# Softmax row sums taken from exponentials of the first scores pass, and K's moves and high parts put on GpSimd

## What was changed

- TensorE's products with ones, GpSimd's sums of the two key halves for them (`pts`), and DVE's reciprocals and divisions are gone.
- In the scores half of a turn ScalarE exponentiates each head's scores in PSUM, in place, with the negated maximum as bias and with the sum of each row as a second output (`exp_sums`: two instructions a head); after eight heads it takes the logarithm of the sums. DVE subtracts that from the negated maximum, and the result takes the place of the maximum in the rows of Q. The scale of the scores is now multiplied into Q when it leaves PSUM.
- A bank of the scores comes free after ScalarE's exponentials, where it came free after DVE's maximum; all 16 heads use four banks in turn.
- The normalised output's high part is taken by ScalarE straight from PSUM, its low part by DVE.
- K's moves to the stacked tile and the high parts of x, ctx and phi/g go to GpSimd in the steady turns, the layer norm's scaling to DVE; of the four moves of Q in a turn's second half ScalarE keeps two and DVE takes two.
- The transposes of the normalised context move from the scores half to head 12 of the first half.
- The last sample's output product runs in halves instead of group by group.

The diff, cut to these parts:

```diff
-        SB = [(DB + ST)[n % 4] if n < 10 else ST[n % 2] for n in range(H)]
+        SB = [(ST + DB)[n % 4] for n in range(H)]
...
 # GpSimd
+            def x_high(s):
+                after(pool, x_in, s, 16)
+                after(pool, Q_full, s, 0)
+                pool.tensor_tensor(xs[:, 0, :], xin[:, :, :].rearrange("p k n -> p (k n)"),
+                                   zero[:, :].to_broadcast([P, KC * N]), ALU.add).then_inc(xH_done[0], 1)
...
+                def k_move(half, j):
+                    after(pool, ST_full, nb, 8 * half - 8)
+                    after(pool, KH_done, nb, half + 1)
...
+                    n = 8 * half + 2 * j
+                    pool.tensor_tensor(kst[0:DH, n:n + 2, :], ks[DH * j:DH * j + DH, 0, 2 * half:2 * half + 2, :].bitcast(F32),
+                                       zero[DH * j:DH * j + DH, :].unsqueeze(1).to_broadcast([DH, 2, C]),
+                                       ALU.add).then_inc(k_moved[half][0], 1)
...
-                    for k in range(H):
-
-                        after(pool, exp_done, cb, k + 1)
-                        if k % 4 == 0:
-                            after(pool, PV_full, cb, k // 4)
-                        pool.tensor_tensor(pts[:, k % 4, :], pt[:, k % 8, 0:C], pt[:, k % 8, C:2 * C],
-                                           ALU.add).then_inc(pts_done[0], 1)
...
+                    if pb is not None:
+                        make_rstd(pb)
+                    for half in range(2):
+                        for j in range(4):
+                            k_move(half, j)
+                    after(pool, k_moved[1], nb, 4)
                 if pb is not None:
-                    make_rstd(pb)
+                    x_high(pb)
+                    x_low(pb)
+                    c_high(pb)
                     c_low(pb)
...
+                    phi_g_parts(pb)
 # ScalarE
+                def exp_sums(n):
+                    after(act, max_done, nb, n + 1)
+                    for t in range(2):
+                        half_bank = SB[n][:, t * C:(t + 1) * C]
+                        last = act.activation(half_bank, half_bank, ACT.Exp, bias=nmx[:, t, n:n + 1],
+                                              accum_out=esum[:, t, n:n + 1])
+                    last.then_inc(sum_done[0], 1)
+
+                def log_sums(half):
+                    after(act, sum_done, nb, 8 * half + 8)
+                    after(act, nlse_done, nb, half)
+                    act.activation(lsum[:, :, 8 * half:8 * half + 8], esum[:, :, 8 * half:8 * half + 8],
+                                   ACT.Ln).then_inc(ln_done[0], 1)
+
+                def out_high(i):
+                    after(act, O_full, cb, 0)
+                    after(act, PV_full, cb, 2 * i + 2)
+                    src = (PV if nb is not None or i == 0 else EB)[:, :].rearrange("p (a t) -> p a t", a=2)
+                    act.activation(os_[:, 0, 2 * i:2 * i + 2, :], src, ACT.Copy).then_inc(oH_done[0], 1)
...
                 if projects:
                     q_high(1)
-                    for j in range(4):
-                        k_move(1, j)
-                    for j in range(4):
+                    if not attends:
+                        for j in range(4):
+                            k_move(1, j)
+                    for j in range(2 if attends else 4):
                         q_move(1, j)
...
+                if attends:
+                    out_high(1)
...
+                    for n in range(8):
+                        exp_sums(n)
+                        if attends and n == 3:
+                            values(0)
+                    log_sums(0)
+                    if attends:
+                        values(1)
+                    for n in range(8, 12):
+                        exp_sums(n)
                 if pb is not None:
...
+                    a_high(pb, 0)
+                    a_high(pb, 1)
+                if projects:
+                    exp_sums(12)
+                    exp_sums(13)
+                if pb is not None:
                     theta_high(pb)
+                if projects:
+                    exp_sums(14)
+                    exp_sums(15)
+                    log_sums(1)
 # DVE
+            def normalise(s):
+                after(dve, aT_full, s, 0)
+                after(dve, nmean_done, s, 1)
+                after(dve, rstd_done, s, 1)
+                for k in range(KC):
+                    dve.tensor_scalar(xhat[:, k, :], cin[:, k, :], nmean[:, k:k + 1], rstd[:, k:k + 1],
+                                      ALU.add, ALU.mult).then_inc(xhat_done[0], 1)
...
-                    dve.reciprocal(rec[:, :], src[:, C:2 * C]).then_inc(rec_done[0], 1)
-                    after(dve, rec_done, cb, g + 1)
-                    dve.tensor_tensor(o32[:, g, :], src[:, 0:C], rec[:, :], ALU.mult).then_inc(o32_done[0], 1)
...
+                def shifts(s, half):
+                    after(dve, ln_done, s, half + 1)
+                    after(dve, max_done, s, 8 * half + 8)
+                    part = slice(8 * half, 8 * half + 8)
+                    dve.tensor_tensor(nlse[:, :, part], nmx[:, :, part], lsum[:, :, part],
+                                      ALU.subtract).then_inc(nlse_done[0], 1)
...
 # TensorE
                 def scores(n):
...
-                    if n < 2:
-                        after(pe, QL_done, nb, n + 1)
-                    elif n >= 4:
-                        after(pe, max_done, nb, n - 3 if n < 12 else n - 1)
+                    if n >= 4:
+                        after(pe, sum_done, nb, n - 3)
+                    elif n >= 2:
+                        after(pe, QL_done, nb, n - 1)
                     elif cb is not None:
-                        after(pe, exp_done, cb, 13 + n)
+                        after(pe, exp_done, cb, 15 + n)
...
                     for s in range(2):
                         for j in range(4):
                             h = 4 * g + j
-                            pe.matmul(dst[DH * j:DH * j + DH, 0:C], vt[:, s, DH * h:DH * h + DH],
-                                      pt[:, (g % 2) * 4 + j, s * C:(s + 1) * C], start=(s == 0), stop=(s == 1))
-                    if nb is None:
-                        for s in range(2):
-                            for j in range(4):
-                                last = pe.matmul(dst[DH * j:DH * j + DH, C:2 * C], ones[:, :],
-                                                 pt[:, (g % 2) * 4 + j, s * C:(s + 1) * C], start=(s == 0), stop=(s == 1))
-                    else:
-                        after(pe, pts_done, cb, 4 * g + 4)
-                        for j in range(4):
-                            last = pe.matmul(dst[DH * j:DH * j + DH, C:2 * C], ones[:, :], pts[:, j, :],
-                                             start=True, stop=True)
+                            last = pe.matmul(dst[DH * j:DH * j + DH, at:at + C], vt[:, s, DH * h:DH * h + DH],
+                                             pt[:, (g % 2) * 4 + j, s * C:(s + 1) * C], start=(s == 0), stop=(s == 1))
                     last.then_inc(PV_full[0], 1)
...
+                        if k == 12 and pb is not None:
+                            a_transposed(pb, CB)
...
-                    if attends and n in V_AT:
-                        v_matmuls(*V_AT[n])
-                    if n == 10:
-                        maxima_transposed(0)
-                    if attends and 6 <= n < 10:
-                        o_matmuls(3 * n - 18, 3 * n - 15)
+                    if attends and n < 5:
+                        v_matmuls(4 * n + 4, 4 * n + 8)
+                    if attends and 5 <= n < 9:
+                        o_matmuls(3 * n - 15, 3 * n - 12)
...
+                    if n == 12:
+                        shifts_transposed(nb, 0)
```

More of the change, by code:

```diff
@@ L272, in stack_k, with shift_rows @@
                 low_rows(s, half, kst, ks[:, 1, :, :], 2 * DH, KL_done)
-            def stack_q(s, half):
-                low_rows(s, half, qst, qs[:, 1, :, :], DH, QL_done)
-                high_again(s, half, qst, 2 * DH, q_moved)
+            def shift_rows(s, half):
+                for a, done in enumerate((mH_done, mL_done)):
+                    after_plain(sp, done, s, half + 1)
+                    sp.dma_start(qst[R_M + a:R_M + a + 1, 8 * half:8 * half + 8, :].bitcast(F32),
+                                 mrow[:, a, :].bitcast(F32)).then_inc(mrow_in[0], 16)
             def load_weight(n):
@@ L317, in turn @@
                         load_x(pb)
-                    stack_q(nb, 0)
+                    low_rows(nb, 0, qst, qs[:, 1, :, :], DH, QL_done)
+                    high_again(nb, 0, qst, 2 * DH, q_moved)
                     if cb is None:
                         load_x(pb)
+                        high_again(nb, 1, kst, DH, k_moved)
+                        low_rows(nb, 1, qst, qs[:, 1, :, :], DH, QL_done)
                     else:
                         stack_k(nb, 1)
[L323 to L330, removed]
```

(186 more changed lines are left out.)

196 lines of the change are left out of this document (66 added, 130 removed).

## The computation

```python
# layer 0: non-local block
W  = einsum('bnc,bcm->bnm', theta_x, phi_x) / N          # theta_x from x, phi_x and g_x from ctx_2048
y  = einsum('bnm,bmc->bnc', W, g_x).transpose(0, 2, 1)
x1 = batch_norm(conv1x1(w_w, w_b, y)) + x
# layer 1: cross-attention of x1 on ctx_2048, 16 heads of 32
a = layer_norm(ctx_2048) * ln_gamma + ln_beta
Q, K, V = heads(x1 @ Wq.T), heads(a @ Wk.T), heads(a @ Wv.T)
scores = where(mask, einsum('bhtd,bhsd->bhts', Q, K) * 32 ** -0.5, -inf)
out = einsum('bhts,bhsd->bhtd', softmax(scores), V) @ Wo.T
return x1 + tanh(gate) * out
```

## Baseline

| | before |
|---|---|
| median of 3 runs | 766.16 us (765.28 to 767.03) |
| the profiled execution | 765.61 us, span 763.8 us |
| mean granted TensorE clock | 0.998 |
| TensorE busy (PE) | 750.2 us, 98% |
| TensorE weight loads (PEld) | 640.2 us, 84% |
| DVE busy | 583.7 us, 76% |
| ScalarE busy (ACT) | 518.4 us, 68% |
| GpSimd busy (POOL) | 352.3 us, 46% |

### Its profile

The page is one execution under the profiler, slowest core; times in us unless marked ns, Lnnn a source line. Parts: engine busy times, 40 slices in busy tenths (PEclk is TensorE's granted clock), DMA queues, the critical chain, the costliest instruction groups (busy, mean ns, idle before and its releaser), DMA issues.

```text
span 763.8 us, 17832 instructions
## 1 busy us (share of the span) xinstructions
PE 750.2 (98%) x6026; PEld 640.2 (84%) x6026; DVE 583.7 (76%) x1016; ACT 518.4 (68%) x872; POOL 352.3 (46%) x362
## 2 busy tenths in 40 slices
PE   7979999999999999999999999999999999999998
PEld 6968788888888888888988888888888988888875
DVE  7586877868777796887868778796887868778686
ACT  7776758576586766758576586766758576586733
POOL 1565544445345544544545445544544545445501
PEclk9999999999999999999999999999999999999999
DMA  7521414133251322514133251322514133250221
GB/s 257 150 75 51 118 58 119 43 89 85 67 127 57 86 53 70 124 57 111 48 91 85 67 127 57 85 54 70 124 57 111 47 89 88 67 127 30 60 55 56
DMA packets 33687, 64.73 MB, mean 85 GB/s; under 512 B 7411, under 2 KB 9091, under 8 KB 31619
## 3 DMA queue, kind: packets, MB, share of 16 engines
q1 hardware_dynamic: 33666, 64.46, 31.1%
HBM read 21.90 MB, written 8.40 MB: 40 GB/s over the span
## 4 chain that ended last, share of the span: by engine, by line
PE 93%; DVE 2%; DMA 2%; ACT 1%; SPq 1%; issue 1%; ACTq 0%; DVEq 0%
PE D L928 24%; PE C L928 22%; PE E L928 11%; PE ST L1090 9%; PE PV L1114 8%; PE ST L1053 5%; PE PV L1124 3%; PE D L1053 3%; PE PV L986 2%; PE C L1011 2%; PE D L937 2%; PE PV L1067 1%; DMA qst<-qst 1%; DMA xin<-x 1%; SPq L255 1%
## 5 line engine op out<-in xcount | busy, mean ns | idle before, releaser
L420 POOL TENSOR_TENSOR pts<-pt 128x256 f32<-128x256 f32 x240 | 175.0, 742 | 216.9 <-ACT pt L520 143.1
L520 ACT ACTIVATE pt<-ST 128x512 f32<-128x512 f32 x248 | 139.2, 589 | 106.3 <-PE ST L1090 106.3
L767 DVE RECIPROCAL rec<-PV 128x256 f32<-128x256 f32 x62 | 109.0, 1758 | 25.0 <-PE PV L1124 20.3
L824 DVE TENSOR_REDUCE nmx<-ST 128x2 f32<-128x512 f32 x160 | 106.7, 683 | 11.6 <-PE ST L1053 9.8
L928 PE MATMUL C<-wv,cs 128*128 128x512 f32 x384 | 109.3, 395 | 0.0
L928 PE MATMUL D<-cs,wk 128*128 128x256 f32 x768 | 101.3, 281 | 0.0
L928 PE MATMUL D<-xs,wq 128*128 128x256 f32 x768 | 100.9, 281 | 0.0
L928 PE MATMUL E<-wo,os_ 128*128 128x512 f32 x360 | 99.7, 399 | 0.2 <-DVE res L844 0.2
L1090 PE MATMUL ST<-qst,kst 99*128 99x256 f32 x496 | 96.5, 292 | 0.0
L928 PEld LDWEIGHTS D<-cs,wk 128*128 128x128 f32 x768 | 95.0, 188 | 0.4 <-DVE wk L727 0.3
L928 PEld LDWEIGHTS D<-xs,wq 128*128 128x128 f32 x768 | 95.0, 188 | 0.1
(11 more groups left out here) (125 smaller groups left out, 1207.0 us busy)
## 6 DMA issues: line engine op xcount, KB each, us to landing
cin<-ctx SPq DMA_DIRECT2D x16, 512.0 KB, 3.6
xin<-x SPq DMA_DIRECT2D x16, 512.0 KB, 4.4
kst<-ks SPq DMA_DIRECT2D x128, 64.0 KB
kst<-kst SPq DMA_DIRECT2D x32, 256.0 KB
qst<-gp SPq DMA_DIRECT2D x128, 64.0 KB
qst<-qst SPq DMA_DIRECT2D x32, 256.0 KB
out<-res SPq DMA_DIRECT2D x15, 512.0 KB, 3.0
pt<-wkT SPq DMA_DIRECT2D x1, 1024.0 KB, 7.1
```

The costliest lines, as they stand in the source:

```text
L420: pool.tensor_tensor(pts[:, k % 4, :], pt[:, k % 8, 0:C], pt[:, k % 8, C:2 * C], ALU.add).then_inc(pts_done[0], 1)
L520: act.activation(pt[:, k % 8, :], TB[k % len(TB)][:, :], ACT.Exp, scale=SCALE).then_inc(exp_done[0], 1)
L767: dve.reciprocal(rec[:, :], src[:, C:2 * C]).then_inc(rec_done[0], 1)
L824: dve.tensor_reduce(nmx[:, :, n], SB[n][:, :].rearrange("p (a s) -> p a s", a=2), AX.X, ALU.max, negate=True).then_inc(max_done[0], 1)
```

## Forecast, written ahead of the run

TensorE was taken to bound the kernel, busy 750.2 of 763.8 us. Sum: 766 - 23 (row sums) - 4 (last sample) + 7 (ScalarE's overhang) + 4 (first and last stretches) = 750 us, range 734 to 772.

## On the chip

New time over old: 1.0484, so slower.

The changed kernel takes 803.5 us (median of 4 runs, 801.81 to 803.85), where the kernel before takes 766.01 us: 1.0484 times as long, with a 95% interval of 1.0465 to 1.0503.

What follows compares the result with a forecast made beforehand.

Steps and rivals of the forecast that it cites:

- GpSimd's new chain: GpSimd's 5 us of moves, then four passes of 2.4 us, claimed to end about a microsecond before its reader needs them.
- The main gain: Row sums by ones taken out of TensorE's own order: 0.35 to 0.4 us for each of 60 groups, 21 to 24 us.
- ScalarE's overhang: Scores stretch: exponentials with sums, 16 to 22 us, outlast TensorE's work by 0.5 us a sample, 7 us in all.
- The first and last stretches: Start and end of the kernel, with less TensorE work beside the sums, claimed to lose about 4 us.
- the last sample: Last sample loses its reciprocals (1.76 us each) and longer sums, claimed to save some 4 us.
- The strongest way to the other side: Scores stretch: each sum's readout costs ScalarE 0.3 us more, over 2 us a sample, kernel 778 us; slower given 0.20.

## Afterwards

### Why the prediction was wrong

The forecast was 750 us, faster; measured were 803.5, slower by 37.5. The main cause is GpSimd: the work put on it made the low part of ctx ready too late for the phi/g product (the product that makes phi and g of the next sample from ctx), TensorE waited there 1.7 us in nearly every turn (27.3 us in all with the opening), and in nine of 14 turns the granted clock fell to half behind that wait and cost 1.6 us more. With the low part of x merely put behind that of ctx in GpSimd's program the kernel took 772.05 us; with the high part of ctx given back to ScalarE, 771.33.

- **"GpSimd's new chain ... ends about a microsecond ahead of its reader."** This is the step that failed: it counted on an overlap for which it gave no row of the reader. The chain's length was well judged: four moves of K and four passes over x and ctx, 14.6 us by the estimate, 13.6 in the trace (330.65 to 344.21). Its room was not: the moves wait for the last transposed scores, and the reader is the phi/g product. From the trace of the kernel before, these scores, the low part of ctx on GpSimd and the phi/g product:

```profile
310.36 0.41 PE L1090 MATMUL ST<-qst,kst 99*128 99x256 f32 x2
...
320.86 2.41 POOL L370 TENSOR_TENSOR cs<-cin,cs 128x1024 fp32r<-128x1024 f32 x1 [2.88 <-ACT cs L451]
...
323.71 1.60 PE L928 MATMUL C<-wpg,cs 128*128 128x256 f32 x12
```

The room was 323.71 - 310.36 = 13.4 us, and the low part of ctx, with neither K's moves nor the high parts ahead of it on GpSimd, ended at 323.27, only 0.44 us before its reader. The change also moves phi/g one head forward and shortens what lies between: in the changed kernel TensorE stood ready 342.62 - 330.01 = 12.6 us behind the start of those scores. A chain of 14.6 us against a room of 13.4 at most was a wait that the rows of before already showed.
- **The clock was not in the sum.** In one turn the granted clock behind the wait of 1.7 us was 0.67, then 0.50, then 0.76, each over a stretch of 1.6 us, and 12 matmuls took 2.43 us where they take 1.60. With the wait filled by 13 useless transposes, and GpSimd as late as before, the turns fell from 48.1 to 46.5 us and the kernel took 785.13 us. So a turn of 48.1 is 44.8 of work, 1.7 of wait and 1.6 of slow clock.
- **The main gain, "21 to 24 us", from TensorE's products with ones.** The mechanism was right and the size too large. With the products with ones left out of the kernel before, it took 750.47 us, 15.1 less than the 765.58 of the kernel before beside it: 0.25 us for each of 60 groups where 0.35 to 0.4 were counted. In that kernel TensorE waits 5.7 us for Q's transfer where it waited 1.9, so 3.8 us of what was freed ahead of the scores seem to have been waited away; the rest of the difference stays open.
- **ScalarE's overhang, "0.5 us a sample", 7 us in all.** The prediction held ScalarE's exponentials with sums against TensorE's time for the scores. It priced a head too high and the effect too low. It read 0.51 us for each of two activations of 128x256 that follow each other; two of 0.557 us that take 1.00 together start 0.44 apart. An exponential with its sum takes 0.45 to 0.46 us from start to start, 0.9 a head where 1.0 to 1.4 were estimated. But TensorE meets ScalarE at the eleventh head, where it needs back a bank (the place of one head's scores in PSUM), and not behind the last scores, where the prediction counted some 4 us of slack. In the changed kernel this is hidden in GpSimd's wait: with the sums left out alone it took 802.55 us. With the high part of ctx on ScalarE and the sums left out it took 757.66 us, 13.7 less than with the sums (771.33): 0.86 us a turn, some 12 us in all for the 7 of the forecast. The Trainium skill, page "ScalarE: Activation LUTs", section "What ACT_TABLE_LOAD costs", gives an activation whose bias is a [128,1] operand 280 ns and 0.833 ns an element, and some 93 ns of overlap back to back. By an estimate from these figures that is 493 ns for 256 elements and 400 ns from start to start; the trace of the changed kernel has 454 to 465 ns, and without sums there are 0.36 us from start to start, both below the page.
- **"The first and last stretches lose about 4 us", the last sample "some 4 us" less.** The opening lost 12.0 us: in it TensorE waits 3.1 us for the first exponentials (as long with the sums left out) and 4.3 for GpSimd, whose chain there stands behind 4.5 us of the output weights' low part, and the granted clock from 50 to 60 us is 0.50, where it was 1.00 in the kernel before. No run took the opening apart, and how its 12 us divide stays open. The end grew by 1.2 us and did not shrink; why is open too. With GpSimd relieved by the high part of ctx on ScalarE the opening was still 9.6 us longer than before, with a granted clock of 0.50 from 45 to 60 us. That is more than the 6.2 us by which the traced execution of that kernel stayed longer: its turns were 3.4 us shorter in all, its end the same.
- **The strongest way to the other side** was named as ScalarE reading out the sums, at 778 us. The side was right and the cause was not: taking the sums off ScalarE moved the time by 1 us.

### What to carry to other kernels

Work that is moved to an engine with idle time must be timed from what releases it to who reads it, and both ends are in the timeline of the kernel before: here the engine was 46% busy in the end and still late in every turn. When a reader moves forward in the same change, its room shrinks twice. A wait in TensorE that the profile gives to "issue" is found by looking for what ended just before it on the other engines, and matmuls that take longer behind it are a reason to read the granted clock there.

### What the hardware showed that was not expected

In the changed kernel a wait of TensorE of 1.67 to 1.70 us, which came in 13 turns, was followed by half the clock in nine of them and by the full clock in four; the runs do not show what decides it. The cost of one such fall was 48.1 - 46.5 = 1.6 us, as much as the wait itself.

A sum taken by an exponential appears as a second instruction of 0.19 to 0.31 us in the trace. It overlaps its neighbours: from start to start it costs 0.1 us. So the 112 us that the readouts add up to are not 112 us of ScalarE's time: with the sums left out of the changed kernel, ScalarE's busy time fell by 43.6 us, from 591.6 to 548.0.
